# Attention with transposed scores handled one bank at a time, the keys' sum accumulated by ScalarE, and outputs copied undivided

### What is the reference?

```python
x = x + attn_a(layernorm(x))     # below
x = x + ffn(layernorm(x))        # routed: 4 of 16 blocks of 64
x = x + attn_b(layernorm(x))     # gated linear attention and gated FFN
x = x + ffn(layernorm(x))

# attn_a: H=16 heads of DH=16, L=512, U=int(0.6*L)
q, k, v = split_heads(x @ Wq + bq), split_heads(x @ Wk + bk), split_heads(x @ Wv + bv)
scores = einsum('bhqd,bhkd->bhqk', q, k) * scale
sparsity = scores.max(axis=-1) - scores.mean(axis=-1)
_, top_idx = top_k(sparsity, U)
attn = softmax(scores[top_idx], axis=-1)
out = zeros.at[top_idx].set(attn @ v)
return out.reshape(b, l, D) @ Wo + bo
```

### Which lines change?

The pair of transposed scores is handled bank by bank, with two semaphores more: each of its two matmuls waits for the exponential of its own bank, and ScalarE runs one exponential of 512 columns for each bank instead of one of 1024 for both. The sum of K over the keys comes from the accumulator of ScalarE's pass that adds the bias, so that VectorE's reduction and the addition of the bias go. The transposed outputs are copied by ScalarE as they are, with their denominators, into an `oa` of 17 columns for each head instead of 16. VectorE inverts the denominators in place, once in a unit, and the second part multiplies them with the mask first and that product with the outputs.

```diff
@@ -197,11 +195,11 @@
...
-    oa = sb("oa", [P, B * NT, D], F32)
+    oa = sb("oa", [P, B * NT, H * OR], F32)
     selT = sb("selT", [P, NT, P], F32)
     w_o = [sb(f"wo_a{i}", [P, NC, D], F32R) for i in range(2)]
     bo_all = sb("bo_all", [P, D], F32)
-    stage = [oa[:, NC * n:NC * (n + 1), :] for n in range(3)]
+    stage = [oa[:, NC * n:NC * (n + 1), 0:D] for n in range(3)]
...
@@ -521,13 +520,10 @@
             src = first_bank[f"{'QK'[which]}{w}"] if first else misc
             last = v.scalar_tensor_tensor(qk_lo[par][which][:, :], src[:, :], bias[:, g:g + 1],
                                           qk_hi[par][which][:, :].bitcast(F32), ALU.add, ALU.subtract)
+            last.then_inc(misc_free, 1)
             if which == 0:
-                last.then_inc(misc_free, 1)
                 return
-            v.tensor_reduce(ksum[:, 0:1], src[:, :], AX_X, ALU.add).then_inc(misc_free, 1)
-            eng.wait_ge(misc_free, freed)
-            link(v.tensor_tensor(ksum[:, 1:2], ksum[:, 0:1], bkL[:, g:g + 1], ALU.add))
-            link(v.tensor_scalar(kmean[:, :], head_of[:, :], ksum[:, 1:2], 1.0 / L, ALU.mult, ALU.mult))
+            link(v.tensor_scalar(kmean[:, :], head_of[:, :], ksum[:, g:g + 1], 1.0 / L, ALU.mult, ALU.mult))
             link(v.tensor_copy(kmean_w[0][:, 0:HU], kmean[:, :]))
             v.tensor_tensor(kmean_w[1][:, 0:HU], kmean[:, :], kmean_w[0][:, 0:HU].bitcast(F32),
                             ALU.subtract).then_inc(kmean_ready, 1)
@@ -555,17 +551,6 @@
             hi, lo, top = (mc[par][:, :, HU * r:HU * (r + 1)] for r in range(3))
             link(v.tensor_scalar(hi.bitcast(F32R), top, -1.0, None, ALU.mult))
             v.scalar_tensor_tensor(lo.bitcast(F32R), top, -1.0, hi, ALU.mult, ALU.subtract).then_inc(mc_ready, 1)
-
-        def outputs(b, g, gr, no):
-
-            eng.wait_ge(task_done, no + 1)
-            src = misc[:, :].rearrange("p (t h c) -> p t h c", t=NT, h=HG)
-            link(v.reciprocal(rden[:, :, :], src[:, :, :, DH]))
-            at = g * P + gr * HG * DH
-            out = oa[:, bass.ts(b, NT), at:at + HG * DH].rearrange("p t (h d) -> p t h d", h=HG)
-            v.tensor_tensor(out, src[:, :, :, 0:DH],
-                            rden[:, :, :].unsqueeze(3).to_broadcast([P, NT, HG, DH]),
-                            ALU.mult).then_inc(misc_free, 1)
 
         def split_weight(n, w, scale):
...
         x_split(1)
...
-                low(0, 1, 1, 4)
+                low(0, 1, 1)
...
@@ -628,11 +612,13 @@
             elif t[0] == "X":
                 x_low(int(t[1]), 2 * (b + 1) + int(t[1]) + 1)
             elif t in "QK":
-                low("QK".index(t), u + 2, g, free_no(u, b, g, t) + 1)
-            elif t == "O0":
-                outputs(b, g, 0, task_no(u, b, g, t))
-            elif t == "O1":
-                outputs(b if g else b - 1, 1 - g, 1, task_no(u, b, g, t))
+                low("QK".index(t), u + 2, g)
+
+        def shares(b, g, freed):
+
+            eng.wait_ge(misc_free, freed)
+            den = oa[:, bass.ts(b, NT), :].rearrange("p t (h c) -> p t h c", c=OR)[:, :, g * HU:(g + 1) * HU, DH]
+            return v.reciprocal(den, den)
 
         def next_max(u, b, g, k):
             at = slot(u, b, g, k)
@@ -647,6 +633,8 @@
         def step(u, b, g, p):
             for k in slots(u, p, 0):
                 next_max(u, b, g, k)
+            if p and any(t[0] == "O1" for t in tasks_of(u, g) if t[1] == p - 1):
+                shares(b if g else b - 1, 1 - g, free_no(u, b, g, "O1") + 1)
             if g == 1 and not is_last(u, 3) and p < NT:
                 last = stats(b + 2, p)
                 if p == NT - 1:
@@ -690,8 +678,7 @@
         for p in range(NGR):
             step(2 * B - 1, B - 1, 1, p)
             choose(range(ROUNDS)[sum(SOONER) + per * p:sum(SOONER) + per * (p + 1)])
-        outputs(B - 1, 1, 1, task_no(2 * B - 1, B - 1, 1, "O0") + 1)
-        eng.wait_ge(misc_free, free_no(2 * B - 1, B - 1, 1, "O0") + 2)
+        link(shares(B - 1, 1, free_no(2 * B - 1, B - 1, 1, "O0") + 2))
         v.memset(const["tiny"][:, 1:2], 0.0).then_inc(task_free, 1 + 2 * 2 * B)
 
...
@@ -716,8 +703,16 @@
         def high(which, par, no, src=misc):
             bias = (bq, bk)[which]
             eng.wait_ge(task_done, no + 1)
-            a.activation(qk_hi[par][which][:, :], src[:, :], ACT.Identity,
-                         bias=bias[:, par:par + 1]).then_inc(hi_ready, 1)
+            a.activation(qk_hi[par][which][:, :], src[:, :], ACT.Identity, bias=bias[:, par:par + 1],
+                         accum_out=ksum[:, par:par + 1] if which else None).then_inc(hi_ready, 1)
+
+        def outputs(b, g, gr, no):
+
+            eng.wait_ge(task_done, no + 1)
+            src = misc[:, :].rearrange("p (t h c) -> p t h c", t=NT, h=HG)[:, :, :, 0:OR]
+            at = (g * HU + gr * HG) * OR
+            out = oa[:, bass.ts(b, NT), at:at + HG * OR].rearrange("p t (h c) -> p t h c", c=OR)
+            a.activation(out, src, ACT.Copy).then_inc(misc_free, 1)
 
         def mean_copy(par, no, before):
             eng.wait_ge(task_done, no + 1)
@@ -738,11 +733,13 @@
 
         def exps(u, p, half):
             n = NGR * u + p
-            eng.wait_ge(sT_done, 2 * n + half + 1)
+            eng.wait_ge(sT_even, 2 * n + half + 1)
             if not (isinstance(u, int) and n < 2):
                 eng.wait_ge(av_done, n - 1)
             at = pair_at(u, half)
-            a.activation(pT[p % 2][half][:, :, :], ps[:, at:at + 2, :], ACT.Exp).then_inc(exp_done, 1)
+            a.activation(pT[p % 2][half][:, 0, :], ps[:, at, :], ACT.Exp).then_inc(exp_even, 1)
+            eng.wait_ge(sT_done, 2 * n + half + 1)
+            a.activation(pT[p % 2][half][:, 1, :], ps[:, at + 1, :], ACT.Exp).then_inc(exp_done, 1)
 
         for c in range(NC):
...
@@ -769,6 +766,10 @@
                 mean_copy(g, no, b + 1)
             elif t == "mx":
                 m_copy(u + 1, no)
+            elif t == "O0":
+                outputs(b, g, 0, no)
+            elif t == "O1":
+                outputs(b if g else b - 1, 1 - g, 1, no)
 
...
         o_out(2 * B - 1, 1)
+        outputs(B - 1, 1, 1, task_no(2 * B - 1, B - 1, 1, "O0") + 1)
 
 
...
@@ -860,18 +862,16 @@
                                  k_st[par][64 * e:64 * e + 3 * DH, j, :], start=True, stop=True)
             last.then_inc(s_done, 1)
 
-        def scores_T(u, par, p, half):
+        def scores_T(u, par, p, half, e):
 
             n = 2 * (NGR * u + p) + half
             j, kt = 2 * (p // NT) + half, p % NT
-            if p == 0 and half == 0:
+            if p == 0 and half == 0 and e == 0:
                 eng.wait_ge(m_in, 32 * u + 32)
             if not (isinstance(n, int) and n == 0):
-                eng.wait_ge(exp_done, n - pair_ahead(u))
-            for e in range(2):
-                last = t_.matmul(bank[pair_at(u, half) + e][:, :], k_st[par][64 * e:64 * e + 64, j, kt * P:(kt + 1) * P],
-                                 q_st[par][64 * e:64 * e + 64, j, :], start=True, stop=True)
-            last.then_inc(sT_done, 1)
+                eng.wait_ge((exp_even, exp_done)[e], n - pair_ahead(u))
+            t_.matmul(bank[pair_at(u, half) + e][:, :], k_st[par][64 * e:64 * e + 64, j, kt * P:(kt + 1) * P],
+                      q_st[par][64 * e:64 * e + 64, j, :], start=True, stop=True).then_inc((sT_even, sT_done)[e], 1)
 
         def products(u, g, p):
...
@@ -980,21 +981,23 @@
             w_b, par, h = at
             scores(NMS + AHEAD + NMS * u + k, (NMS + AHEAD + k) % 2, par, w_b, h)
 
-        def next_scores_T(u, g, p, half):
+        def next_scores_T(u, g, p, half, e):
             if p < NGR - 1:
-                scores_T(u, g, p + 1, half)
+                scores_T(u, g, p + 1, half, e)
             elif not is_last(u, 1):
-                scores_T(u + 1, 1 - g, 0, half)
+                scores_T(u + 1, 1 - g, 0, half, e)
 
         def step(u, b, g, p):
             for k in slots(u, p, 0):
                 next_scores(u, b, g, k)
-            next_scores_T(u, g, p, 0)
+            next_scores_T(u, g, p, 0, 0)
+            next_scores_T(u, g, p, 0, 1)
             for t in tasks_at(u, g, p, "E"):
                 task(u, b, g, t)
             for k in slots(u, p, 1):
                 next_scores(u, b, g, k)
-            next_scores_T(u, g, p, 1)
+            next_scores_T(u, g, p, 1, 0)
+            next_scores_T(u, g, p, 1, 1)
             products(u, g, p)
             for t in tasks_at(u, g, p, "L"):
...
@@ -1187,6 +1190,7 @@
     top8 = [sb(f"top8_b{s}", [P, NT, 8], F32) for s in range(2)]
     lmax = [sb(f"lmax{s}", [P, NT], F32) for s in range(2)]
     mask = [sb(f"mask{s}", [P, NT, NE], F32) for s in range(2)]
+    share = [sb(f"share{s}", [P, NT, H], F32) for s in range(2)]
     stat = [sb(f"stat_b{s}", [P, NT, 6], F32) for s in range(2)]
     mv = [sb(f"mv_b{s}", [P, NT, 2], F32) for s in range(2)]
     ve = [sb(f"ve_b{s}", [P, NT], F32) for s in range(2)]
```

(39 more changed lines are left out.)

### Where does the old version spend its time?

One profiled execution on the slowest core, in us unless ns is written; L12 is line 12 of the kernel. 1 busy time (PEld: TensorE's weight loads), 2 busy tenths in 40 slices (PEclk: granted clock), 3 DMA queues, 4 the chain that ended last, 5 costly groups with the idle time before them and its releaser, 6 DMA issues.

```text
span 1612.5 us, 25607 instructions
## 1 busy us (share of the span) xinstructions
PE 1471.2 (91%) x8855; PEld 1056.9 (66%) x8904; DVE 1114.8 (69%) x2184; ACT 661.2 (41%) x922; POOL 548.9 (34%) x696
## 2 busy tenths in 40 slices
PE   8889989989898479999979799999999999999898
PEld 7434334434343168888857587878878787878787
DVE  7778887888787955555557768577585757757532
ACT  1566666667666312222233333334333233432221
POOL 6445544455541023323221332333232333332420
PEclk9899999999999779999999999999999999999999
DMA  5323223222221030020100100101010010100001
GB/s 139 81 54 74 58 57 74 55 60 67 48 53 44 8 127 27 27 66 27 35 27 14 40 1 14 27 1 39 0 39 0 13 26 0 39 0 14 14 1 26
DMA packets 56414, 61.04 MB, mean 38 GB/s; under 512 B 15733, under 2 KB 41637, under 8 KB 56349
## 3 DMA queue, kind: packets, MB, share of 16 engines
q1 hardware_dynamic: 42653, 43.89, 10.5%
q0 software_dynamic: 13408, 16.29, 4.7%
q10 hardware_dynamic: 288, 0.00, 0.0%
HBM read 25.51 MB, written 8.90 MB: 21 GB/s over the span
## 4 chain that ended last, share of the span: by engine, by line
PE 42%; issue 26%; DVE 17%; POOL 9%; ACT 5%; another core or an unknown queue 0%; DMA 0%; DVEq 0%; POOLq 0%; SPq 0%; ACTq 0%
PE ps L1886 11%; PE ps L1914 9%; DVE mc L549 5%; PE ps L885 4%; POOL h L1491 3%; PE ps L858 3%; PE ps L872 3%; PE ps L1897 2%; POOL kT L1464 2%; PE ps L827 2%; PE ps L815 2%; ACT pT0a L745 1%; PE ps L1926 1%; DVE race L670 1%; PE ps L1872 1%
## 5 line engine op out<-in xcount | busy, mean ns | idle before, releaser
L549 DVE TENSOR_REDUCE mc<-ps 128x2 f32<-128x1024 f32 x256 | 306.1, 1220 | 39.0 <-PE ps L858 38.4
L1914 PE MATMUL ps<-w_hi,h 128*128 128x256 f32 x1024 | 218.8, 298 | 6.9 <-DVE h L1726 6.9
L282 POOL DMA_DIRECT2D k_st<-k_hi x256 | 123.5, 488 | 235.5 <-PE ps L872 225.1
L1793 ACT ACTIVATE h<-ps 128x512 fp32r<-128x512 f32 x128 | 75.5, 598 | 308.0 <-PE ps L1944 187.6
L1914 PEld LDWEIGHTS ps<-w_hi,h 128*128 128x128 f32 x1024 | 165.3, 188 | 13.3 <-DVE h L1726 11.2
L1886 PE MATMUL ps<-xT_b,w_hi 128*128 128x512 f32 x512 | 166.8, 407 | 0.0
L1726 DVE SCALAR_TENSOR_TENSOR h<-ps,h 128x512 fp32r<-128x512 f32 x128 | 87.5, 690 | 111.7 <-ACT h L1793 109.7
L858 PE MATMUL ps<-k_st,q_st 48*128 48x512 f32 x512 | 129.2, 502 | 34.0 <-DVE mc L549 30.7
L1491 POOL TENSOR_TENSOR h<-hf,h 128x512 fp32r<-128x512 f32 x56 | 72.4, 1293 | 254.6 <-DVE h L1739 254.6
L858 PEld LDWEIGHTS ps<-k_st,q_st 48*128 48x128 f32 x512 | 48.5, 186 | 156.7 <-DVE mc L549 83.5
L1914 PE MATMUL ps<-w_lo,h 128*128 128x256 f32 x512 | 142.9, 279 | 0.0
(11 more groups left out here) (271 smaller groups left out, 3379.2 us busy)
## 6 DMA issues: line engine op xcount, KB each, us to landing
q_st<-q_hi SPq DMA_DIRECT2D x256, 32.0 KB, 2.2
k_st<-k_hi POOLq DMA_DIRECT2D x256, 32.0 KB, 2.0
q_st<-q_lo SPq DMA_DIRECT2D x128, 32.0 KB, 2.0
k_st<-k_lo POOLq DMA_DIRECT2D x128, 32.0 KB, 2.0
x<-in_x_dram SPq DMA_DIRECT2D x8, 512.0 KB, 3.8
x_dram<-x SPq DMA_DIRECT2D x8, 512.0 KB, 2.9
yn<-x_dram SPq DMA_DIRECT2D x16, 256.0 KB, 4.5
x<-x_dram SPq DMA_DIRECT2D x16, 256.0 KB, 3.9
```

The source lines that it names most:

```text
L282: eng.dma_start((q_st, k_st)[which][par][64 * e + DH * r:64 * e + DH * r + DH, j, :].bitcast(F32), src[(2 * j + e) * DH:(2 * j + e + 1) * ...
L549: v.tensor_reduce(mc[par][:, qt, 2 * HU + j:MC:NPAIR], ps[:, at:at + 2, :], AX_X, ALU.max).then_inc(max_done, 1)
L1793: a.activation(h[s][m % 2][0][:, :], ps[:, RING[s] + m % 2, :], ACT.Relu).then_inc(F[s]["relu"], 1)
L1914: last = t_.matmul(ps[:, ACC[s] + t // 2, (t % 2) * D:(t % 2 + 1) * D], h[s][m % 2][a][:, t * P:(t + 1) * P], ws[k][:, m, :], start=m == 0 ...
```

### How fast was the old version?

| what | value |
|---|---|
| time, median of three | 1618.99 us |
| span of the profiled execution | 1612.5 us |
| TensorE matmul busy | 1471.2 us (91%) |
| VectorE busy | 1114.8 us (69%) |
| ScalarE busy | 661.2 us (41%) |
| GpSimd busy | 548.9 us (34%) |

### What was expected?

TensorE and VectorE were both taken as nearly full, with VectorE's work between maxima delaying TensorE. Gains of 1.2 us in each of sixteen units (19 us) plus 2 us at the selection gave 1598 us, range 1579 to 1613.

### What happened to the run time?

Change in run time: -0.45%.

The changed kernel took 1611.47 us (median of seven executions, 1605.24 to 1613.18) beside 1618.64 us for the kernel before, a ratio of 0.9955 with a 95% interval of 0.9940 to 0.9971: 7 us, a little under half a per cent, faster. The profiled execution spans 1606.5 us (1612.5 before).

What follows compares the result with a forecast made beforehand.

Steps and rivals of the forecast that it cites:

- The direction: Whole kernel: faster by over 0.5% at 0.80, as work VectorE puts between maxima delays TensorE's next scores.
- I take 1.2 us in a unit, times sixteen, 19 us: Sixteen units of attention: 2.05 us less VectorE work and bank-by-bank refilling return 1.2 us each, 19 us together.
- The cap: Units of attention: TensorE's about 3.1 us of idle in a unit limits what can come back.
- The round trip between TensorE and ScalarE: Transposed scores: one bank refills while the other is exponentiated, so waits (34.7 us before pT1b alone) mostly go.
- The rival named as strongest: Transposed score pairs: separate waits cost 0.15 us each, 38 us, giving about 1647 us; slower by over 0.5%: 0.07.
- ScalarE's added work: Units on ScalarE: split exponentials add 2.8 us, two output copies 1.0 us, lifting 21 to about 25 us.
- The selection: Selection of queries at the end, where VectorE alone is full: 2 us gained.
- The second part: Part after the selection: pays eight small linked multiplies, mostly hidden.

### Why was the prediction right in direction and too large?

- **The direction** (faster, because work leaves a VectorE that stands between TensorE's scores) was right: the kernel went from 1618.64 to 1611.47 us. The time also lay within the stated range of 1579 to 1613 us, but that says little: the range reached to 6 us below the time before.
- **The step that failed: "I take 1.2 us in a unit, times sixteen, 19 us".** A unit gained 0.33 us (two units from 61.45 to 60.80). The forecast let 2 us of relief return 1.2, capped only by TensorE's 3.1 us of idle. The cap was far lower. With the row maxima cut to a quarter of their columns, 13 us less for VectorE in a unit, two units of the kernel before still took 60.42 us, 0.5 us less in a unit; the same cut in the changed kernel gave nothing (60.80 us with and without it). The keys' sum alone, moved to ScalarE, brought the kernel before to 60.41 us. **This is the main cause of the small gain:** VectorE held TensorE back by only some 0.5 us in a unit, and the bank-by-bank handling took 0.2 of it back. TensorE's idle did not vanish, it changed its releaser: with light maxima it waited 21.4 us of 400 for exponentials (9.1 before) and 7.6 us for the transfers that stack q, and 1.7 instead of 25.6 for maxima. TensorE was still idle (400 - 366.6) / (400 / 30.2) = 2.5 us in a unit. How much the unit would gain if one of these waits went is not shown.
- **The round trip between TensorE and ScalarE "mostly goes": wrong.** The forecast took it from the 34.7 us that ScalarE waits for TensorE before one of its four exponentials; what TensorE waited for exponentials was only 9.1 us of 400. And the bank-by-bank handling took 0.2 us a unit back instead of giving some. With the keys' sum and the outputs on ScalarE but the scores in pairs, two units took 60.38 us and the kernel 0.9928 of the time before; with the bank-by-bank handling added, 60.80 us and 0.9955. The handling alone gave a ratio of 1.0000. The cost is that of two exponentials for one: the products stand behind the pair of matmuls in TensorE's order, the second of these waits until the second exponential has freed its bank, and that ends 1.09 us after the start of the first (mean of 208) where one exponential of both banks took 1.02. From the start of the exponential to the products it was 1.56 us instead of 1.50 at the 3.8 pairs of a unit that waited for one. With the exponentials split and the two matmuls still behind one wait, two units took 60.97 us, 0.59 more than with one exponential; the separate waits gave back 0.17 of that, as a first matmul that goes sooner leaves the products waiting for the second. The Trainium skill ("TensorE: Matmul & The Clock Gate", The mechanism) says that matmuls start and end in program order and that those on different rows of the array overlap. By that rule the trace agrees: an undisturbed pair took 0.40 to 0.50 us, one with its second matmul held back 0.98, and the products behind that one started 0.92 us after it.
- **The rival named as strongest** (the pair falls apart and costs 0.15 us for each of 16 x 16 pairs, 1647 us) had the mechanism half right. Pairs do fall apart, but 3.8 of 16 in a unit, and each costs 0.06 us against one exponential and one wait, from the longer exponentials and not from the separate waits. Putting the two matmuls together again behind two exponentials made it slower, not faster (two units 60.97 us against 60.80).
- **ScalarE's added work** was forecast at 2.8 us a unit for the exponentials from 2 x 0.598 us. The second starts 0.49 us after the first in the mean, so the two take 0.06 us more together than one of 1024 columns, and the addition is about 16 x 0.06 = 1.0 us. ScalarE stood at 72.94% of 30.4 us, 22 us of a unit, where 25 were forecast. The Trainium skill ("ScalarE: Activation LUTs", What ACT_TABLE_LOAD costs) says that passes back to back overlap by about 93 ns. By the trace it is 0.58 - 0.48 = 0.10 us (the pair at 248.18 and 248.66 us), which agrees.
- **The selection** was forecast at 2 us and gave 3.8 (44.42 to 40.58 us): besides three divisions, a stop of 2.22 us for TensorE's transposes went. With only the keys' sum moved and the outputs left on VectorE it stayed at 44.40 us.
- **The second part** was to pay eight small multiplies, "mostly hidden". They were: after the last of them the changed kernel is 0.25 us behind. Yet from the copy of the mask to the end it took 5.2 us more, with TensorE longer at the lower clock (a granted clock of 0.86 instead of 0.94 in one stretch of 50 us). Four kernels with undivided outputs took 1055.4 to 1056.7 us there, four with divided ones 1050.4 to 1053.2. The forecast had no term for this, and whether it belongs to the change stays open.
- **The sum as it came out:** about fifteen unit lengths x 0.33 + 3.8 = 8.7 us, beside 7.2 measured; without the bank-by-bank handling 15 x 0.53 + 3.8 = 11.8, beside 0.0072 x 1617.55 = 11.6 measured. That it fits so well is partly luck, as these sums put the second part at nothing.

### What carries over to other kernels?

The busy share of an engine and the idle time of the one behind it do not say what taking work off is worth. When two loops (scores and maxima, transposed scores and exponentials) share one in-order TensorE, relief of one can pay only until the other's wait takes over, here after 0.5 us. A cheap way to find that cap is to make the suspected instruction four times smaller and look at the period of the loop. Splitting a hand-over into halves gave only 0.17 us in two units here, as the products next in TensorE's queue could not use the first half, and the two half instructions cost 0.59.

### What did the runs show of the hardware?

- A span of two matmuls can count as busy while the second waits. TensorE's busy time rose from 89.85 to 95.04 us in 100 with the same work, so "busy" alone would have told the story backwards; the mean of one matmul (420 and 415 ns) beside the time of the group of transposed scores (87.8 and 109.9 us of 400) shows it.
- Taking the sum of K along in ScalarE's pass (its accumulator output) costs a separate short instruction after the pass, 192 ns, and leaves the pass as long as it was (689 beside 687 ns):

```profile
L706 ACT ACTIVATION_READ_ACCUMULATOR k_hi<-ps,bk 128x1 f32 x12 | 2.3, 192 | 0.0
```

- Two ScalarE passes of 512 columns back to back take 1.09 us where one of 1024 takes 1.02.
- The length of two steady units repeats within 0.2 us in one execution (0.3 with light maxima), while executions of one kernel differ by 5 to 9 us (1605.24 to 1613.18 for the changed one) and the granted clock of like stretches by up to 0.08. For changes below half a per cent that length told the parts apart where whole times hardly could.
